# Adapter products in pairs between other TensorE work, ones-products behind the first weighing, and loads behind the row of maxima

## The chip, the cores and the metric

One core of a Trainium2 chip runs the whole program in one launch. The metric is the device time of an execution in microseconds (us), lower is better. The program is hand-ordered: each engine (TensorE = PE, VectorE = DVE, ScalarE = ACT, GpSimd = POOL, SyncE = SP, which issues DMAs) runs its own list of instructions in the order in which it was written, and semaphores are the only thing that holds one list back for another.

## The reference, cut

A transformer block on x of 4 x 512 x 512 in fp32: layer norm, attention of 16 heads of 32 with low-rank adapters (rank 16) on the four projections, then layer norm and a gated feed-forward layer with 2:4 sparsification.

```python
def lora_linear(x, W, b, Bm, Am):
    out = jnp.einsum('bld,od->blo', x, W) + b
    upd = jnp.einsum('blr,or->blo', jnp.einsum('bld,rd->blr', x, Bm), Am)
    return out + SCALING * upd                       # SCALING = 8 / 16
...
q, k, v = (split_heads(lora_linear(x, W, b, Bm, Am)) for each of q, k, v)
attn = jax.nn.softmax(jnp.einsum('bhqd,bhkd->bhqk', q, k) * SCALE, axis=-1)
out = lora_linear(merge_heads(jnp.einsum('bhqk,bhkd->bhqd', attn, v)), Wo, bo, Bo, Ao)
...
x = x + attention(layernorm(x))
h = silu(layernorm(x) @ w_gate) * (layernorm(x) @ w_up)
x = x + sparsify_2to4(h) @ w_down                    # w_gate, w_up: 512 x 2048
```

## The kernel before, in words

**Products in parts.** Every large product is made of three: each operand is split into a high part in a reduced fp32 form and the rest (hi and lo), and a chunk of 128 rows of contraction is hi*hi, lo*hi and hi*lo, 128x512 each (L348, L349, L350). The high part is ScalarE's copy (L748), the low part a subtraction by VectorE or GpSimd (L695, L988, L996, L1020, L1036).

**Adapters.** For each of the four matrices the product of its two adapter factors (`lora`, L446: contraction over 16 rows, 128x512, in plain fp32, which runs as two instructions) is made in four chunks c into a PSUM bank, VectorE adds it to the weights (`add_lora`, L1012, `w_raw`), ScalarE makes the high part of the sum and GpSimd or VectorE the low part. Matrices 0 to 3 are q, k, v, o. The factors come by four DMAs that ScalarE issues first of all.

**The start.** TensorE: six adapter products of q and k, the four transposes of the normalised first x (L452, 128x512 each in four pieces), the last two adapter products, the projections of group 0 (q0 and k0, 12 matmuls each), the four adapter products of v, the projections of group 1 (q1, k1), then the maxima of group 0. The adapters of o stand far behind, in group 2, one in each of its units 0, 2, 4 and 6.

**Groups and units.** Attention runs in 16 groups n of four heads; four groups make a batch b, and a group's place in its batch is its slot. A group has 16 units u (4 key tiles x 4 heads). In a unit TensorE makes scores (`scores`, L463: the last row of the 97 carries the negated maxima of the row, from the tile `row_max`), the maxima product of the unit that lies 5 ahead (`maxima`, L476, whose two banks are emptied by VectorE's reduction L1002), and a chunk (three matmuls) of a projection, if one is left for that place: slots 0 and 3 project v, slots 1 and 2 the output (with the residual and the second layer norm behind it), and units 8 to 15 the q and k of group n+3. In each fourth unit it weighs v by the exponentials of the key tile before (`weigh`, L496, eight instructions of 32 columns).

**Sums and reciprocals.** At u = 2 of group n the softmax denominators of group n-1 are made by four products with ones (`sums`, L509, eight instructions, into the bank of the transposes). VectorE inverts them in four reciprocals (L1026) at the units of a table (`RECIP_AT`, by slot), divides at the unit of `NORM_AT` (L1031), and ScalarE and VectorE make the parts `oT` of the result (L1036) a unit or two later.

**The row of maxima.** At u = 12 of group n TensorE transposes the maxima of group n+1 (L485), ScalarE copies them to `row_max` and issues the DMA that lays them into the row of the stack (L788). `scores(n+1, 0)` waits for its landing (`row_loaded`).

**SP's queue.** In each group SP first issues the 12 DMAs that build the stack of group n+2 (L256). In slot 1 of the later batches it then stores two tiles of x after attention (L278, waiting for each), loads the next two tiles of the residual (L274), and the tiles of the next batch's x (L271, two DMAs of 512 KB). In the group n = 13 three loads of feed-forward weights (L281) stand ahead of these.

## Time and profile before

| | us |
|---|---|
| median of 3 executions (1009.63 to 1012.5) | 1012.0 |
| profiled execution | 1010.9 |
| its span on the core | 1009.1 |
| TensorE busy in the span | 971.1 (96%) |
| VectorE, ScalarE, GpSimd busy | 659.4, 357.0, 308.9 |
| mean granted TensorE clock | 0.988 |

TensorE is busy in 96% of the span, so a step counts if it takes time from TensorE's list, if it moves the end of a wait of TensorE, or if it changes the clock that TensorE is granted (the share of the higher of its two levels, 2.4 and 1.2 GHz). The other engines count where TensorE waits for them. The lines of the profile are those of the kernel before; in the changed kernel the numbers shift by a few lines.

### The profile page before, as it was taken

What the parts mean: (1) busy time and instruction counts of PE and PEld (TensorE: products, weight loads), DVE (VectorE), ACT (ScalarE), POOL (GpSimd) and SP (SyncE); (2) the same over time, 40 slices, a digit from 0 to 9 for tenths busy, and PEclk for the clock granted to TensorE, in tenths of its full rate; (3) what the DMA queues carried; (4) which work ended last, traced back from release to release, by engine and by line L of the source; (5) the groups of instructions that cost most, each with busy time, mean ns of one, the idle gap of its engine ahead of it and who ended that gap; (6) DMA issues with size and microseconds to landing.
All of it is one profiled execution on the core that took longest, in us unless ns stands there. A gap on an engine that the chain in (4) does not pass through costs nothing.

```text
span 1009.1 us, 12038 instructions
## 1 busy us (share of the span) xinstructions
PE 971.1 (96%) x4400; PEld 705.2 (70%) x4400; DVE 659.4 (65%) x947; ACT 357.0 (35%) x573; POOL 308.9 (31%) x239
## 2 busy tenths in 40 slices
PE   4999999999999999799999999999999999999997
PEld 2675466556666666456778788888888888888886
DVE  4478788878786878685676665456555655467435
ACT  2235455544554555464322231312322123221120
POOL 4226556766676667867010000000000000000000
PEclk9999899999999999899999999999999999999999
DMA  6363322343234334620020210100201002010012
GB/s 229 74 157 95 74 56 69 82 120 89 68 82 128 86 69 103 186 84 16 28 105 1 79 48 0 42 1 21 63 1 42 1 1 84 0 43 5 38 42 84
DMA packets 27289, 65.41 MB, mean 65 GB/s; under 512 B 4768, under 2 KB 5024, under 8 KB 25440
## 3 DMA queue, kind: packets, MB, share of 16 engines
q1 hardware_dynamic: 26592, 64.25, 22.4%
q8 instruction: 36, 0.59, 0.2%
q10 hardware_dynamic: 640, 0.39, 0.1%
q14 instruction: 21, 0.17, 0.1%
HBM read 31.99 MB, written 7.34 MB: 39 GB/s over the span
## 4 chain that ended last, share of the span: by engine, by line
PE 93%; DVE 2%; DMA 2%; issue 1%; ACT 1%; ACTq 0%
PE bank L348 24%; PE bank L349 23%; PE bank L350 23%; PE bank L496 7%; PE bank L463 6%; PE bank L476 6%; PE bank L446 2%; PE bank L509 2%; PE bank L452 2%; DMA stack<-row_max 1%; DMA lora_raw<-lora_in 1%; DVE neg_max L1002 1%; DVE xnT_lo L988 0%; DVE recip L1026 0%; DVE xn2T_lo L988 0%
## 5 line engine op out<-in xcount | busy, mean ns | idle before, releaser
L1002 DVE TENSOR_REDUCE neg_max<-bank 128x1 f32<-128x512 f32 x256 | 171.7, 676 | 84.1 <-PE bank L476 84.0
L850 ACT ACTIVATE probs<-bank 128x512 f32<-128x512 f32 x256 | 152.5, 598 | 190.6 <-PE bank L463 183.7
L735 POOL TENSOR_TENSOR p_sum<-p_sum,probs 128x512 f32<-128x512 f32 x128 | 173.6, 1379 | 18.0 <-ACT probs L850 16.8
L348 PE MATMUL bank<-xn2T_hi,gu_hi 128*128 128x512 f32 x384 | 149.7, 390 | 0.0
L350 PE MATMUL bank<-xn2T_hi,gu_lo 128*128 128x512 f32 x384 | 149.4, 389 | 0.0
L349 PE MATMUL bank<-xn2T_lo,gu_hi 128*128 128x512 f32 x384 | 149.4, 389 | 0.0
L1158 DVE TENSOR_TENSOR h<-bank,silu 128x512 f32<-128x512 f32 x60 | 41.1, 688 | 154.5 <-PE bank L350 154.3
L735 POOL TENSOR_TENSOR p_sum<-probs 128x512 f32<-128x512 f32 x64 | 83.4, 1321 | 131.8 <-ACT probs L850 131.8
L463 PE MATMUL bank<-stack 97*128 97x512 f32 x256 | 106.4, 416 | 8.2 <-DMA stack<-row_max 8.2
L348 PE MATMUL bank<-dn_hi,hT_hi 128*128 128x512 f32 x256 | 100.6, 393 | 4.1 <-DVE y L1166 2.1
L476 PE MATMUL bank<-stack 96*128 96x512 f32 x256 | 103.2, 405 | 1.2 <-DVE neg_max L1002 1.2
L349 PE MATMUL bank<-dn_lo,hT_hi 128*128 128x512 f32 x256 | 100.2, 392 | 0.0
L907 ACT ACTIVATE silu<-bank 128x512 f32<-128x512 f32 x64 | 38.0, 597 | 175.6 <-PE bank L350 175.6
L350 PE MATMUL bank<-dn_hi,hT_lo 128*128 128x512 f32 x256 | 100.1, 391 | 0.0
L348 PEld LDWEIGHTS bank<-xn2T_hi,gu_hi 128*128 128x128 f32 x384 | 72.1, 188 | 16.8 <-issue 1.7
L350 PEld LDWEIGHTS bank<-xn2T_hi,gu_lo 128*128 128x128 f32 x384 | 72.1, 188 | 15.1
L349 PEld LDWEIGHTS bank<-xn2T_lo,gu_hi 128*128 128x128 f32 x384 | 72.1, 188 | 14.8
L748 ACT ACTIVATE hT_hi<-h 128x2048 fp32r<-128x2048 f32 (+1 forms) x19 | 30.9, 1643 | 141.7 <-PE bank L350 85.1
L463 PEld LDWEIGHTS bank<-stack 97*128 97x128 f32 x256 | 48.8, 191 | 38.5 <-issue 23.6
L496 PE MATMUL bank<-probs,v_sb 128*32 128x512 f32 x512 | 70.8, 626 | 2.6 <-ACT probs L850 1.7
L1026 DVE RECIPROCAL recip<-bank 128x128 f32<-128x128 f32 x64 | 59.7, 941 | 8.3 <-PE bank L509 8.3
L476 PEld LDWEIGHTS bank<-stack 96*128 96x128 f32 x256 | 49.2, 192 | 14.8 <-DVE neg_max L1002 4.0
(110 smaller groups left out, 1565.2 us busy)
## 6 DMA issues: line engine op xcount, KB each, us to landing
stack<-qk_parts SPq DMA_DIRECT2D x192, 128.0 KB, 2.3
gu_raw<-w_gu_in SPq DMA_DIRECT2D x16, 512.0 KB, 3.6
x_in<-x_in SPq DMA_DIRECT2D x8, 512.0 KB, 4.6
x_res<-x_in SPq DMA_DIRECT2D x16, 256.0 KB, 3.0
dn_raw<-w_down_in SPq DMA_DIRECT2D x4, 1024.0 KB, 4.9
x_dram<-x_res SPq DMA_DIRECT2D x12, 256.0 KB, 2.1
x_in<-x_dram SPq DMA_DIRECT2D x6, 512.0 KB, 4.6
y<-x_dram SPq DMA_DIRECT2D x3, 1024.0 KB, 7.1
```

The source lines that it names most:

```text
L348: nc.tensor.matmul(dst, a_hi, b_hi, start=first, stop=False)
L349: nc.tensor.matmul(dst, a_hi, b_lo, start=False, stop=False)
L350: return nc.tensor.matmul(dst, a_lo, b_hi, start=False, stop=last)
L463: nc.tensor.matmul(ps_s[u % 2][:], held[0:STACK + 1, 1, j, kt * P:(kt + 1) * P], held[0:STACK + 1, 0, j, :], start=True, stop=True).then_i ...
L476: nc.tensor.matmul(ps_m[i % 2][:], held[0:STACK, 0, j, t * P:(t + 1) * P], held[0:STACK, 1, j, :], start=True, stop=True).then_inc(m_ready, 1)
L496: mm = nc.tensor.matmul(ps_o[j * HD:(j + 1) * HD, :], v_sb[:, kt, head * HD:(head + 1) * HD], probs[:, kt % 2, j, :], start=kt == 0, stop= ...
L735: nc.gpsimd.tensor_tensor(p_sum[:, j, :], a, probs[:, kt % 2, j, :], ALU.add)\
L850: nc.scalar.activation(probs[:, kt % 2, j, :], ps_s[u % 2][:], ACT.Exp, scale=SCALE)\
L907: nc.scalar.activation(silu[:, j % 2, :], src[:], ACT.Silu).then_inc(silu_done, 1)
L1002: nc.vector.tensor_reduce(neg_max[:, n % 2, i:i + 1], ps_m[i % 2][:], AX.X, ALU.max, negate=True)\
L1026: nc.vector.reciprocal(recip[:, at], ps_x[:, at]).then_inc(recip_done, 1)
L1158: nc.vector.tensor_tensor(h[:, j, :], src, silu[:, j % 2, :], ALU.mult).then_inc(h_ready, 1)
```

## The change

Four edits.

**1. Adapters of q and k.** On TensorE the products of q and k now stand in pairs: q0 k0, two transposes, q1 k1, two transposes, q2 k2, q3 k3. The semaphore on the four loads of factors becomes one for each matrix. VectorE's additions stand between its parts of x in the same way, and it takes the last low part of q's weights over from GpSimd.

**2. Adapters of v and o.** Those of o leave group 2 and stand in pairs with those of v, three pairs behind the first three chunks of q1 and the fourth behind the second chunk of k1. So eight products lie inside the projections of group 1, where four of v stood ahead of them. GpSimd makes all low parts of o at the start (VectorE made them in group 3).

**3. Sums.** The ones-products of group n-1 move from u = 2 to right behind the weighing of u = 4. The reciprocals of slots 0, 2 and 3 move to u = 5 to 8, the division and the `oT` parts behind them to u = 9 to 11 where they stood before that.

**4. Loads behind the row.** In slot 1 SP waits, behind the two stores and ahead of the loads of residual tiles and of the next x, for the row of maxima of the next group to have landed.

```diff
-RECIP_AT = ({3: 0, 4: 1, 5: 2, 6: 3}, {6: 0, 8: 1, 10: 2, 11: 3}, {3: 0, 4: 1, 6: 2, 7: 3}, {3: 0, 4: 1, 5: 2, 6: 3})
-NORM_AT = (7, 14, 8, 7)
+RECIP_AT = ({5: 0, 6: 1, 7: 2, 8: 3}, {6: 0, 8: 1, 10: 2, 11: 3}, {5: 0, 6: 1, 7: 2, 8: 3}, {5: 0, 6: 1, 7: 2, 8: 3})
+NORM_AT = (9, 14, 9, 9)
...
-        ps_lora = [[banks[i] for i in of] for of in ((0, 1, 2, 0), (3, 6, 7, 3), (6, 7, 0, 1), (4, 5, 4, 5))]
+        ps_lora = [[banks[i] for i in of] for of in ((0, 2, 6, 0), (1, 3, 7, 2)) * 2]
...
+                    sp.wait_ge(row_loaded, 16 * (n + 2))
+                    if b:
                         for t in range(2):
                             sp.wait_ge(x2_stored[t], 32 * (b - 1) + 16)
                             load_x_res(b - 1, t + 2)
                     load_x_in(b + 2)
...
+            lora_pair(0, 0)
             pe.wait_ge(consts_ready, 3)
             for t in range(TT):
+                if t == 2:
+                    lora_pair(0, 1)
                 if t >= 2:
                     pe.wait_ge(ln_done, t - 1)
                 transpose_x(0, t, ps_pj[t % 2])
+            lora_pair(0, 2)
+            pe.wait_ge(lora_done[0], 2)
+            lora_pair(0, 3)
...
-            for c in range(KT):
-                lora(2, c).then_inc(lora_ready[2], 1)
             for m in range(2):
                 for c in range(KT):
                     project_q(("qk"[m], 1), c)
+                    if m == 0 and c < KT - 1:
+                        lora_pair(2, c)
+                    if m == 1 and c == 1:
+                        pe.wait_ge(lora_done[2], 2)
+                        lora_pair(2, KT - 1)
...
                     if u % GH == 0 and (n or u):
                         weigh(*((n, u // GH - 1) if u else (n - 1, KK - 1)))
+                    if u == GH and n:
+                        sums(n - 1)
...
-                    if n == 2 and u in LORA_O_PE:
-                        bank_free(("lora", LORA_O_PE[u]))
-                        lora(3, LORA_O_PE[u]).then_inc(pj_ready[LORA_O_PE[u] % 2], 1)
...
-                    if u == 2 and n:
-                        sums(n - 1)
...
-            weight_lo(0)
+            weight_lo(0, range(3))
             weight_lo(1, range(2))
             weight_lo(2)
+            weight_lo(3)
```

The first rows of TensorE's list, from the first adapter product on. Before:

```order
L446 MATMUL bank<-lora_raw 128x512 [waits lora_loaded]
L446 MATMUL bank<-lora_raw 128x512 x5
L452 MATMUL bank<-ident,x_in 128x128 [waits xn_ready,consts_ready]
L452 MATMUL bank<-ident,x_in 128x128 x3
L452 MATMUL bank<-ident,x_in 128x128 [waits xn_ready]
L452 MATMUL bank<-ident,x_in 128x128 x3
L452 MATMUL bank<-ident,x_in 128x128 [waits xn_ready,ln_done]
L452 MATMUL bank<-ident,x_in 128x128 x3
L452 MATMUL bank<-ident,x_in 128x128 [waits xn_ready,ln_done]
L452 MATMUL bank<-ident,x_in 128x128 x3
L446 MATMUL bank<-lora_raw 128x512 [waits lora_done_q]
L446 MATMUL bank<-lora_raw 128x512 [waits lora_done_k]
L348 MATMUL bank<-xnT_hi,w_hi_q 128x512 [waits w_lo_done_q,ln_done]
```

After:

```order
L445 MATMUL bank<-lora_raw 128x512 [waits lora_loaded_q]
L445 MATMUL bank<-lora_raw 128x512 [waits lora_loaded_k]
L451 MATMUL bank<-ident,x_in 128x128 [waits xn_ready,consts_ready]
L451 MATMUL bank<-ident,x_in 128x128 x3
L451 MATMUL bank<-ident,x_in 128x128 [waits xn_ready]
L451 MATMUL bank<-ident,x_in 128x128 x3
L445 MATMUL bank<-lora_raw 128x512 x2
L451 MATMUL bank<-ident,x_in 128x128 [waits xn_ready,ln_done]
L451 MATMUL bank<-ident,x_in 128x128 x3
L451 MATMUL bank<-ident,x_in 128x128 [waits xn_ready,ln_done]
L451 MATMUL bank<-ident,x_in 128x128 x3
L445 MATMUL bank<-lora_raw 128x512 x2
L445 MATMUL bank<-lora_raw 128x512 [waits lora_done_q]
L445 MATMUL bank<-lora_raw 128x512
L347 MATMUL bank<-xnT_hi,w_hi_q 128x512 [waits w_lo_done_q,ln_done]
```

The transposes stand behind two adapter products where six stood, and the rest of the products lies between and behind them.

TensorE's list from the last chunk of k0 into q1. Before (v's four products in one row):

```order
L350 MATMUL bank<-xnT_hi,w_lo_k 128x512
L446 MATMUL bank<-lora_raw 128x512 [waits lora_done_k,lora_done_q]
L446 MATMUL bank<-lora_raw 128x512 x3
L348 MATMUL bank<-xnT_hi,w_hi_q 128x512 [waits pj_free0]
L349 MATMUL bank<-xnT_lo,w_hi_q 128x512
L350 MATMUL bank<-xnT_hi,w_lo_q 128x512
L348 MATMUL bank<-xnT_hi,w_hi_q 128x512
L349 MATMUL bank<-xnT_lo,w_hi_q 128x512
```

After (the two without a further wait are v's and o's second products):

```order
L349 MATMUL bank<-xnT_hi,w_lo_k 128x512
L347 MATMUL bank<-xnT_hi,w_hi_q 128x512 [waits pj_free0,lora_done_k,lora_done_q]
L348 MATMUL bank<-xnT_lo,w_hi_q 128x512
L349 MATMUL bank<-xnT_hi,w_lo_q 128x512
L445 MATMUL bank<-lora_raw 128x512 [waits lora_loaded_v]
L445 MATMUL bank<-lora_raw 128x512 [waits lora_loaded_o]
L347 MATMUL bank<-xnT_hi,w_hi_q 128x512
L348 MATMUL bank<-xnT_lo,w_hi_q 128x512
L349 MATMUL bank<-xnT_hi,w_lo_q 128x512
L445 MATMUL bank<-lora_raw 128x512 x2
```

A pair of products now follows each chunk, and q1 starts where v's four products did.

SP's list in group 13 (slot 1 of the last batch), behind the stack of group 15 and from the loads of feed-forward weights on. Before:

```order
L281 DMA gu_raw<-w_gu_in 128x1024 x3
L278 DMA x_dram<-x_res 128x512 [waits pj_free0]
L278 DMA x_dram<-x_res 128x512 [waits pj_free1]
L274 DMA x_res<-x_in 128x512 [waits x2_stored0]
L274 DMA x_res<-x_in 128x512 [waits x2_stored1]
L271 DMA x_in<-x_dram 128x1024 [waits x2_stored1,x2_stored0,ln_ready]
```

After:

```order
L277 DMA gu_raw<-w_gu_in 128x1024 x3
L274 DMA x_dram<-x_res 128x512 [waits pj_free0]
L274 DMA x_dram<-x_res 128x512 [waits pj_free1]
L270 DMA x_res<-x_in 128x512 [waits x2_stored0,row_loaded]
L270 DMA x_res<-x_in 128x512 [waits x2_stored1]
L267 DMA x_in<-x_dram 128x1024 [waits x2_stored1,x2_stored0,ln_ready]
```

The first load of the residual now waits for the row of maxima as well, and all that follows in SP's list stands behind it.

## Rows read from the trace of the kernel before

**Rows 1.** The chain that ended last, by engine, share of the span.

```profile
PE 93%; DVE 2%; DMA 2%; issue 1%; ACT 1%; ACTq 0%
```

**Rows 2.** TensorE's waits by line: us in total, times, longest.

```profile
PE bank L446 <- DMA lora_raw<-lora_in: 9.8, 1, 9.8
PE bank L463 <- DMA stack<-row_max: 8.2, 4, 5.8
...
PE bank L476 <- DVE neg_max L1002: 1.2, 2, 0.6
```

**Rows 3.** TensorE's timeline at the start: start, duration, instruction, count [idle before].

```profile
9.76 5.49 PE L446 MATMUL bank<-lora_raw 16*128 16x512 f32 x12 [9.76 <-DMA lora_raw<-lora_in]
15.18 1.97 PE L452 MATMUL bank<-ident,x_in 128*128 128x128 f32 x8
...
24.26 2.07 PE L446 MATMUL bank<-lora_raw 16*128 16x512 f32 x2 [2.58 <-DVE w_raw_k L1012]
26.25 0.80 PE L348 MATMUL bank<-xnT_hi,w_hi_q 128*128 128x512 f32 x1
...
29.83 0.63 PE L350 MATMUL bank<-xnT_hi,w_lo_q 128*128 128x512 f32 x1
...
33.95 3.79 PE L446 MATMUL bank<-lora_raw 16*128 16x512 f32 x8
...
42.00 0.39 PE L348 MATMUL bank<-xnT_hi,w_hi_k 128*128 128x512 f32 x1
...
44.74 0.63 PE L476 MATMUL bank<-stack 96*128 96x512 f32 x2
```

**Rows 4.** VectorE's timeline at the start, in the same columns.

```profile
9.92 1.92 DVE L982 TENSOR_SCALAR x_in<-x_in,mv,rstd 128x512 f32<-128x512 f32 x4 [1.22 <-POOL rstd L690]
...
18.42 1.88 DVE L1012 SCALAR_TENSOR_TENSOR w_raw_q<-bank,w_raw_q 128x512 f32<-128x512 f32 x3
```

**Rows 5.** Stretches: busy us of PE, PEld, DVE, ACT, POOL, granted PEclk, DMA share, GB/s.

```profile
34.00:37.60 3.60, 3.60 (x9) 1.35 (x8) 2.64 (x4) 1.97 (x4) 0.74 (x1) 0.98 0.16 35
37.60:41.00 3.40, 3.40 (x9) 2.66 (x9) 0.69 (x1) 1.21 (x2) 3.40 (x4) 0.52 0.88 204
```

**Rows 6.** The same view of group 2, from its first weighing to the next group's.

```profile
109.20:139.40 30.20, 28.30 (x106) 13.62 (x105) 22.77 (x31) 14.33 (x27) 15.98 (x13) 0.83 0.23 53
```

**Rows 7.** ScalarE's timeline: the row of maxima of group 14 is issued.

```profile
419.15 0.51 ACTq L788 DMA_DIRECT2D stack<-row_max  x1
```

**Rows 8.** SP's timeline just ahead of it.

```profile
416.47 0.91 SPq L274 DMA_DIRECT2D x_res<-x_in  x2
417.49 0.84 SPq L271 DMA_DIRECT2D x_in<-x_dram  x2
```

**Rows 9.** TensorE's timeline at the beginning of group 14.

```profile
425.65 0.77 PE L463 MATMUL bank<-stack 97*128 97x512 f32 x1 [5.80 <-DMA stack<-row_max]
...
426.77 1.93 PE L496 MATMUL bank<-probs,v_sb 128*32 128x512 f32 x8
...
430.03 0.40 PE L463 MATMUL bank<-stack 97*128 97x512 f32 x1
```

**Rows 10.** The DMAs of the tile `row_max`, all 16.

```profile
DMA to landing us min/median/max: 1.8/1.8/6.4
```

**Rows 11.** TensorE's timeline around the sums in group 7.

```profile
222.13 0.40 PE L350 MATMUL bank<-w_hi_o,oT_lo 128*128 128x512 f32 x1
222.46 1.07 PE L509 MATMUL bank<-p_sum,ones 128*32 128x512 f32 x8
223.45 0.50 PE L463 MATMUL bank<-stack 97*128 97x512 f32 x1
```

**Rows 12.** VectorE by line: count | busy us, mean ns | idle before.

```profile
L1002 DVE TENSOR_REDUCE neg_max<-bank 128x1 f32<-128x512 f32 x256 | 171.7, 676 | 84.1 <-PE bank L476 84.0
L1026 DVE RECIPROCAL recip<-bank 128x128 f32<-128x128 f32 x64 | 59.7, 941 | 8.3 <-PE bank L509 8.3
...
L1031 DVE TENSOR_TENSOR o_raw<-o_raw,recip 128x512 f32<-128x512 f32 x16 | 20.3, 1271 | 0.1
```

## What the change does to the time: the prediction

> **What bounds the kernel now.** I read the chain that ended last first, then TensorE's waits, then the timeline of the places that the change touches. The chain runs 93% through TensorE [rows 1], so three things count: instructions that TensorE's list loses or gains, waits of TensorE that end at another time, and the clock that it is granted. Its waits are few [rows 2]. Two of them bear on this change: the start, where the first adapter product waits 9.8 us for its factors, and the row of maxima, 8.2 us in four waits, 5.8 of them in one. All costs are set against the profiled execution, 1010.9 us (span 1009.1 and 1.8 around it); the median of the three runs is 1012.0, 0.1% above it.
>
> Three durations serve throughout [rows 3]. A matmul of 512 columns takes 0.23 us at the high clock (12 of them from 42.00 to 44.74) and 0.45 at the low one (8 from 26.25 to 29.83). An adapter product is two instructions: six took 15.18 - 9.76 = 5.42 at the start, 0.90 each; at the low clock one took 26.25 - 24.26 = 1.99, its end included. Eight narrow products (a weighing, or the sums) take about 1.2 with the gaps before and behind them: from 222.46 to 223.45 is 0.99, and about 0.1 on each side stands beyond the usual step [rows 11].
>
> **Part 1, adapters of q and k.** The number of products doesn't change, only their place. The transposes began at 15.18, though the normalised first tile is there at about 9.92 + 0.5 = 10.4 [rows 3, 4]; behind two products instead of six they begin between 10.5 and 11.6. From there stand four transposes (1.97 for two, so 3.9) and six products. At the low clock that is 3.9 + 6 x 1.7 to 1.99 = 14.1 to 15.9, so q0 starts at 24.6 to 26.4, where it started at 26.25. At the high clock throughout it is 2.0 + 5.4 = 7.4, and q0 could start from 19 to 20; then the additions and parts of the weights (0.6 each, from 1.88 for three [rows 4]) follow one another on VectorE, ScalarE and GpSimd and are late next. The rows show the low clock behind a run of adapter products: q0, right behind one, ran its first eight matmuls at 0.45 [rows 3]. I take **-1.5** us, near the low-clock end, with ends of 0 and -6.5.
>
> **Part 2, adapters of v and o.** Before, v's four products and the 24 matmuls of q1 and k1 lasted from 33.95 to 44.74, 10.8 us [rows 3]. Now there are eight products: at the high clock throughout 24 x 0.23 + 8 x 0.90 = 12.7, so +1.9. But in the rows the four products of v were made in a stretch in which TensorE was busy for 3.60 of 3.60 us, and the stretch behind it was granted 0.52, though its matmuls stand back to back [rows 5]; by 42.00 the clock was back [rows 3]. So adapter products, busy as they look, did not hold the clock here. In the new order pairs of them stand behind every three matmuls. I take it that the clock falls behind the second pair and returns within the run of nine matmuls behind the third: 3 + 3 matmuls and four products at the high clock (1.4 + 3.6 = 5.0), three matmuls and a pair at the low one (1.3 + 4.0 = 5.3), nine matmuls at both (5 x 0.45 + 4 x 0.23 = 3.2), a pair and six at the high one (1.8 + 1.4 = 3.2). That is 16.7, so **+5.9**. If the clock is low from the first pair to the end, it is 0.7 + 1.8 + 6 x 1.99 + 21 x 0.45 = 23.9, so +13. The additions, eight at 0.6, keep up with products at 0.9 and more. The last of them, o's fourth, ends some 0.7 behind its product, beside the last six matmuls (1.4), so the maxima don't wait for it. The low parts of o on GpSimd stand behind v's, and nothing reads them before the output projection in batch 1.
>
> The Trainium skill (TensorE: Matmul & The Clock Gate, Part 1: The HAM clock gate) says that the clock follows how busy TensorE has lately been: sustained work releases it, idling throttles it. By that rule interleaving with matmuls leaves no idling, the clock holds, and the part costs +1.9 and not +5.9. The busy 3.60 us that were followed by 0.52 speak against so plain a reading [rows 5].
>
> **Part 2, group 2 without o's adapters.** From weighing to weighing the group lasted 30.2 us at a mean clock of 0.83 [rows 6]: the adapter products, and the waits around them, cost TensorE time and the clock as well. Without them TensorE has 16 scores, 16 maxima and 24 matmuls of q and k, 56 x 0.23 = 12.9, and four weighings and the sums, 5 x 1.2 = 6.0: 18.9. VectorE is longer. It was busy for 22.77 [rows 6]; less four additions of 0.68 that is 20.1. The sums are done at 5 x 2 x 0.23 + 3 x 1.2 = 5.9, since no projection stands in the first half of this group. Ahead of that VectorE can do five maxima and a part of k, 3.7; the other 16.4 come behind, and of them a maximum belongs behind the closing weighing: 5.9 + 16.4 - 0.5 = 21.8. So **-8.4**, with ends of -7 (VectorE is held up once more by two maxima) and -11.3 (TensorE's sum alone).
>
> **Part 3, sums.** Side by side with a weighing the sums spare one pair of gaps, about 0.19 [rows 11], in 15 groups: -2.8 at most. Against it, the reciprocals of slots 0, 2 and 3 stand in four units in a row and the division right behind. Over these five units VectorE has five maxima, four reciprocals and a division, 5 x 0.60 + 4 x 0.87 + 1.27 = 7.8 (a maximum's 0.68 and a reciprocal's 0.94 [rows 12] overlap the next by 0.08), where TensorE with a projection takes 5 x 5 x 0.23 = 5.8. The excess is 2.0. The two banks of maxima let VectorE fall behind by about two units less one reduction, 2 x 1.17 - 0.7 = 1.6. So about 0.4 reaches TensorE in each of three groups of slot 0, about 1.0 in slot 2, where the addition of the output stands among them, and little in slot 3, where they stood as close before: 3 x 0.4 + 3 x 1.0 - 2.8 = +1.4; I take **+1.2**, with ends of -2.8 and +5.
>
> **Part 4, loads behind the row.** The row of group 14 was issued at 419.15 [rows 7], right behind two loads of x_res and two of 512 KB each for x_in [rows 8]; it took 6.4 us where the median is 1.8 [rows 10], and scores started at 425.65, after 5.8 us of waiting [rows 9]. With the loads behind it, it lands at about 421.0 and scores start at 421.1: -4.5. The wait was also followed by the low clock until 430.03: two matmuls, a weighing and three matmuls took 4.4, at the high clock 5 x 0.23 + 1.2 = 2.4, so -2.0. The other three waits share 8.2 - 5.8 = 2.4 us; two of them are in the groups 6 and 10 behind the same kind of loads, -1.6. Sum **-8.1**, ends -6 and -8.5. What is late next: the loads themselves, by up to 5 us. The residual tile is first read by GpSimd and then by VectorE's addition behind the fourth unit of the next group, some 6 to 9 us on, and nothing else on SP's list waits for its place before the end of the group; I cost that at nothing, and at up to 1 us a group in three groups if the cover is gone.
>
> **Sum.** -1.5 + 5.9 - 8.4 + 1.2 - 8.1 = -10.9, so **1000.0**.
>
> **The rivals.** *One: the clock holds through the interleaved adapters.* Part 2 then costs +1.9: 996.0, and down to 991 if the start holds it too. Rows 5 speak against it; for it speaks that matmuls now stand between the products. This is the way the skill's rule on busy time would have it. *Two: the clock is low through the whole stretch*, +13: 1007.1. Against it, nine matmuls in a row brought the clock back before [rows 3]. *Three: the row of group 14 stays late*, because not the loads but the stack's or the weights' DMAs ahead of it filled the queues, so that the new wait does nothing: 1000.0 + 8.1 = 1008.1. For it, SP's loads were issued only 1.7 to 2.7 us ahead of the row. Against it, 15 of 16 rows, with the stack's DMAs ahead of all, landed much sooner. *Four, the slower side: VectorE's backlog behind the moved reciprocals.* If the banks of maxima absorb none of it, because VectorE enters these units behind, TensorE waits 2.0 in each of the 11 groups whose reciprocals moved: +22 - 2.8 in place of +1.2, so 1018. At 1.1 us a group it ends level with before, from 1.4 it is measurably slower. Against it, TensorE waited only 1.2 us for maxima in the whole program [rows 2], with reciprocals in four units running in slots 0 and 3.
>
> **How the numbers follow.** A measurement of this kernel can tell about 0.3%, 3 us, from no change. The forecast (997 to 1004) has 0.48, rival one 0.27, two 0.10, three 0.08, four 0.07. Leaving out four, the upper half of three and the lowest part of one gives 991.5 to 1007.5. Faster than 1007.9: the forecast, one, two and half of three, 0.88; within 0.3%: 0.05; slower: 0.07.
>
> **What would show it.** TensorE's first transposes at 10.5 to 11.6 and q0 at about 25; the stretch of q1 and k1 at 16 to 17 us with a low granted clock in its middle (rival one: 12.7 at the full clock); the first maxima some 4 to 5 us later than 44.74; group 2 at 21.8 with a clock near 1.00; the wait for the row of maxima at 2 us instead of 8.2, with that of group 14 near 1.2; the wait for maxima between 1 and 5 us instead of 1.2 (rival four: 20). The forecast is wrong if group 2 stays above 24, if the row of group 14 lands later than 2.5 us behind its issue, or if the waits for maxima grow beyond 10.

## The result, and the profile after

| | before | after |
|---|---|---|
| median of 4 executions (range), us | 1011.33 (1009.63 to 1012.5) | 984.88 (984.11 to 987.65) |
| ratio, 95% interval | | 0.9745, 0.972 to 0.977 |
| profiled execution / its span, us | 1010.9 / 1009.1 | 984.3 / 982.5 |
| TensorE busy, us | 971.1 | 955.0 |

The forecast was 1000.0, with a range of 991.5 to 1007.5. The change made the kernel 26 us faster, well over twice the gain that I had worked out. Later series of the same kernel gave 990.62 and 989.61 (ratios 0.9789 and 0.9788), so 2.1 to 2.6% is what the change brings; why its executions spread is part of the experiments below.

The page of the changed kernel: busy time, and the chain that ended last by engine, where [rows 1] had TensorE alone at 93%.

```profile
PE 955.0 (97%) x4400; PEld 702.0 (71%) x4400; DVE 649.2 (66%) x944; ACT 356.2 (36%) x573; POOL 317.3 (32%) x242
...
PE 86%; DVE 5%; POOL 5%; issue 2%; ACT 1%; DMA 1%; ACTq 0%; SPq 0%; POOLq 0%
```

The instructions of TensorE are as many as before, yet it is busy for 16 us less. Its waits, in the columns of [rows 2]:

```profile
PE bank L445 <- DMA lora_raw<-lora_in: 4.2, 1, 4.2
PE bank L451 <- DVE x_in L987: 3.2, 1, 3.2
PE bank L475 <- DVE neg_max L1007: 2.4, 5, 0.7
...
PE bank L462 <- DMA stack<-row_max: 2.1, 2, 1.2
```

The wait for the row of maxima is down from 8.2 to 2.1 as forecast, the one for maxima up by 1.2. The surprise is in the timeline of the start, which answers to [rows 3]:

```profile
4.16 3.90 PE L445 MATMUL bank<-lora_raw 16*128 16x512 f32 x4 [4.16 <-DMA lora_raw<-lora_in]
11.21 1.94 PE L451 MATMUL bank<-ident,x_in 128*128 128x128 f32 x8 [3.15 <-DVE x_in L987]
13.08 2.08 PE L445 MATMUL bank<-lora_raw 16*128 16x512 f32 x4
15.09 1.97 PE L451 MATMUL bank<-ident,x_in 128*128 128x128 f32 x8
16.99 3.78 PE L445 MATMUL bank<-lora_raw 16*128 16x512 f32 x8
20.70 0.80 PE L347 MATMUL bank<-xnT_hi,w_hi_q 128*128 128x512 f32 x1
...
29.90 1.13 PE L445 MATMUL bank<-lora_raw 16*128 16x512 f32 x4
...
31.84 1.13 PE L445 MATMUL bank<-lora_raw 16*128 16x512 f32 x4
...
39.68 0.70 PE L475 MATMUL bank<-stack 96*128 96x512 f32 x2
```

Read the counts: a pair of adapter products, four instructions, takes 1.13 us at 29.90, and 2.08 at 13.08 where the clock is low. In [rows 3] a product alone, two instructions, took 2.07 at the low clock. **Two products of different matrices take as long as one.**

The table sets the two traces side by side, stretch by stretch (starts of TensorE's instructions; groups counted from weighing to weighing):

| stretch | before | after | difference | forecast |
|---|---|---|---|---|
| to the start of q0 | 26.25 | 20.70 | -5.6 | -1.5 |
| q0 and k0 | 7.70 | 8.41 | +0.7 | 0 |
| start of q1's part (with v's block) to the first maxima | 10.79 | 10.57 | -0.2 | +5.9 |
| group 2, units 0 to 12 | 24.26 | 15.43 | -8.8 | -8.4 |
| rows of groups 14, 6 and 10 | | | -6.5 - 2.1 | -8.1 |
| sums and reciprocals, all other quarters of the groups | | | -2.5 | +1.2 |

The rest, -1.6, lies behind the groups, where both kernels run the same instructions: behind a wait of 2.14 us near the end, TensorE's next matmuls stood 0.43 apart in the profile of the kernel before and 0.23 apart in this one. Later profiles of the changed kernel lost these 1.6 as well, so they aren't the work of the change.

In group 2 the sums now stand against the first weighing:

```profile
103.78 1.06 PE L495 MATMUL bank<-probs,v_sb 128*32 128x512 f32 x8
...
107.98 1.06 PE L495 MATMUL bank<-probs,v_sb 128*32 128x512 f32 x8
108.87 1.04 PE L508 MATMUL bank<-p_sum,ones 128*32 128x512 f32 x8
...
125.16 1.06 PE L495 MATMUL bank<-probs,v_sb 128*32 128x512 f32 x8
```

From weighing to weighing the group lasts 125.16 - 103.78 = 21.4 us, where [rows 6] had 30.2 and the forecast 21.8. The rows of maxima, in the columns of [rows 10]:

```profile
DMA to landing us min/median/max: 1.8/1.8/2.5
```

### The profile page after: what moved, and what is told of

Read it like the earlier page. It is cut to its first block, busy times and chain, and to the rows that moved or that the text cites. A ratio compares the mean times of both kernels' runs of the same rounds, so it can differ in the third digit from the quotient of the medians.

```text
span 982.5 us, 12043 instructions
## 1 busy us (share of the span) xinstructions
PE 955.0 (97%) x4400; PEld 702.0 (71%) x4400; DVE 649.2 (66%) x944; ACT 356.2 (36%) x573; POOL 317.3 (32%) x242
## 4 chain that ended last, share of the span: by engine, by line
PE 86%; DVE 5%; POOL 5%; issue 2%; ACT 1%; DMA 1%; ACTq 0%; SPq 0%; POOLq 0%
PE bank L347 23%; PE bank L348 22%; PE bank L349 22%; PE bank L495 6%; PE bank L475 5%; PE bank L462 4%; POOL p_sum L743 4%; PE bank L451 1%; PE bank L508 1%; DVE neg_max L1007 1%; PE bank L445 1%; DVE x_in L987 1%; POOL rstd L697 1%; DMA x_in<-x_in 1%; DVE o_raw L1032 1%
## 5 line engine op out<-in xcount | busy, mean ns | idle before, releaser
L743 POOL TENSOR_TENSOR p_sum<-p_sum,probs 128x512 f32<-128x512 f32 x128 | 175.6, 1394 | 16.9 <-ACT probs L857 15.9
L462 PE MATMUL bank<-stack 97*128 97x512 f32 x256 | 103.8, 405 | 2.3 <-DMA stack<-row_max 2.1
L495 PE MATMUL bank<-probs,v_sb 128*32 128x512 f32 x512 | 68.2, 604 | 3.0 <-DVE xnT_lo L993 2.0
```

The source lines that it names most:

```text
L462: nc.tensor.matmul(ps_s[u % 2][:], held[0:STACK + 1, 1, j, kt * P:(kt + 1) * P], held[0:STACK + 1, 0, j, :], start=True, stop=True).then_i ...
L495: mm = nc.tensor.matmul(ps_o[j * HD:(j + 1) * HD, :], v_sb[:, kt, head * HD:(head + 1) * HD], probs[:, kt % 2, j, :], start=kt == 0, stop= ...
L743: nc.gpsimd.tensor_tensor(p_sum[:, j, :], a, probs[:, kt % 2, j, :], ALU.add)\
```

## The experiments

Every kernel below is the changed kernel with one edit, timed beside the kernel before on the same chip. The ratio is to that, with its 95% interval. The changed kernel itself has 0.9745 in its first series and 0.979 in the two later ones, on other chips. The times expected in the first eight experiments set out from the first series, 985, and most were measured 2 to 5 us higher. So what a part is worth is read from the traces first, and each trace is one execution.

### What a pair of products costs

**Two of one matrix at each place.** The products stay where they are, only which two stand together changes.

```diff
+SAME = (((2, 0), (2, 1)), ((3, 0), (3, 1)), ((2, 2), (2, 3)), ((3, 2), (3, 3)))
...
-                        lora_pair(2, c)
+                        for mm_, cc in SAME[place]:
+                            lora(mm_, cc).then_inc(lora_ready[mm_], 1)
...
```

> The changed kernel, with the eight adapter products of v and o at the same four places inside q1 and k1, but two of one matrix at each place (v0 v1, o0 o1, v2 v3, o2 o3) instead of one of each. Theory A (products of two matrices read different partitions of the factors' tile and run side by side in the array, two of one matrix can't): each place goes from 1.05 us to about 1.9, so q1's start to the first maxima goes from 10.6 to about 14.0 at the high clock, and the time from 985 to 988.5 (up to 992 if the longer places also bring the clock down). Rival B (a product costs 0.53 at the high clock, whichever matrix it is of, and what was gained is the clock): 10.6 us and 985 as in the changed kernel.

Measured: 993.9 us (0.9832, 0.9797 to 0.9868). TensorE's timeline at the four places, and the stretch around the third (columns of [rows 5]):

```profile
29.17 1.98 PE L446 MATMUL bank<-lora_raw 16*128 16x512 f32 x4
...
31.97 2.16 PE L446 MATMUL bank<-lora_raw 16*128 16x512 f32 x4
...
35.64 3.78 PE L446 MATMUL bank<-lora_raw 16*128 16x512 f32 x4
...
43.49 2.16 PE L446 MATMUL bank<-lora_raw 16*128 16x512 f32 x4
```

```profile
35.60:43.40 7.80, 7.80 (x14) 3.97 (x13) 2.13 (x3) 1.95 (x3) 3.79 (x4) 0.50 0.41 95
```

The same four instructions take 1.98 instead of 1.13 at the high clock, by nothing but the matrix that they belong to. Theory A holds, rival B falls. The longer places also brought the low clock (0.50), so the stretch to the first maxima grew from 10.6 to 18.7, more than the 14 of the theory. The time lies above the 992 expected too; the profile also lost 4.1 us in group 2, by the hold-up described further down. The factors of matrix m lie on the 16 partitions from 32m on, so the two products of a pair read different partitions. The Trainium skill (TensorEngine Tiling (Array Packing), Key Properties) states that tiles of the array "operate independently" and can work in parallel; the rows 1.13 and 1.98 agree.

**The four pairs in one block ahead of q1.**

```diff
+            for c in range(KT):
+                lora_pair(2, c)
             for m in range(2):
                 for c in range(KT):
                     project_q(("qk"[m], 1), c)
-                    if m == 0 and c < KT - 1:
-                        lora_pair(2, c)
...
```

> The changed kernel, with the four pairs of v and o in one block ahead of q1, where the kernel before had v's four products alone. Theory A (the pairing saves, the place doesn't): the block takes 4 x 1.05 = 4.2 at the high clock, the stretch to the first maxima 9.7 to 10.8, the time 984 to 985.5. Rival C (matmuls between the pairs are what keeps the clock): behind the block the clock falls as it did before, some nine matmuls at 0.45 instead of 0.23, the stretch takes 12 to 13, the time is 987.

Measured: 989.04 us (0.9781, 0.9745 to 0.9816). TensorE's block, and the stretch behind it:

```profile
28.43 2.84 PE L445 MATMUL bank<-lora_raw 16*128 16x512 f32 x12
31.86 1.43 PE L445 MATMUL bank<-lora_raw 16*128 16x512 f32 x4 [0.58 <-DVE w_raw_v L1012]
```

```profile
33.20:36.00 2.80, 2.80 (x9) 2.21 (x8) 1.59 (x3) 2.25 (x4) 2.80 (x3) 0.51 0.53 122
```

Three pairs take 2.8 us at the high clock, 0.95 each; the fourth waits 0.6 for the addition that frees its bank, and behind the block the clock fell as it did before [rows 5]. The stretch, 28.43 to 40.06, is 11.6: half-way between the two theories. So pairing is what saves (eight products for 4.8 us, their wait included, where v's four took 3.7), and the place is worth about 1 us. That is a difference of one profile; in time the block can't be told from the changed kernel (0.9789 and 0.9788 in its later series). The time is above both expectations; the profile lost 5.4 us in group 2, by the same hold-up.

### The parts, undone one by one

**The start as before.** Six adapter products, four transposes, q3 and k3, behind all four loads.

```diff
-            lora_pair(0, 0)
+            for m in range(4):
+                pe.wait_ge(lora_loaded[m], 16)
+            for c in range(KT - 1):
+                for m in range(2):
+                    lora(m, c).then_inc(lora_ready[m], 1)
...
```

> The changed kernel with the first part undone: six adapter products of q and k, four transposes, q3, k3, and the first product waits for all four loads of factors. If the start gained by its order: q0 starts at 26.2 instead of 20.7 and all behind it is 5.5 later, 990.4. If later waits (the parts of k's weights, the stacks) would have taken most of it back: q0 at 26.2 but the first maxima less than 3 us later, 987 to 988.

Measured: 992.63 us (0.9819, 0.9781 to 0.9856). q0 started at 25.98, 5.3 later. The first maxima came at 47.74, 8.1 later than in the changed kernel, since the clock also fell between the pairs:

```profile
34.82 1.13 PE L445 MATMUL bank<-lora_raw 16*128 16x512 f32 x4
...
39.16 2.08 PE L445 MATMUL bank<-lora_raw 16*128 16x512 f32 x4
...
45.18 1.13 PE L445 MATMUL bank<-lora_raw 16*128 16x512 f32 x4
```

```profile
39.10:41.20 2.10, 2.10 (x6) 0.54 (x5) 0.12 (x1) 0.78 (x2) 1.27 (x1) 0.50 0.58 133
```

Nothing of the start was taken back later. In time the part shows less: 2 to 3 us against the later series of the changed kernel, 7.8 against its first. The middle row is my forecast's low clock, in the kernel in which I had not put it: the clock does fall in the interleaved stretch in some profiles (here, in the next experiment, without the wait for the row, and with the oT parts moved, further down), and holds in others.

**The changed order, behind all four loads.**

```diff
+            for m in range(4):
+                pe.wait_ge(lora_loaded[m], 16)
             lora_pair(0, 0)
```

> The changed kernel in its order, but the first adapter product waits for all four loads of factors, as before (about 9.8 us instead of 4.2). If the order made the gain of the start: the first pair runs from 9.8 to 11.7 at the low clock, the transposes start 0.5 later than now, the time is 985.5. If the earlier first product made it: q0 starts some 5 us later, 990.

Measured: 989.12 us (0.9799, 0.976 to 0.9839); the first pair ran at 9.78, the transposes at 11.79, q0 at 21.31, 0.6 later than in the changed kernel (its first maxima 2.2 later, by the low clock again). So the 5.6 of TensorE's first wait (9.8 to 4.2) that the change seems to win is hardly worth anything: the transposes wait for the normalised x in either case. The order made the gain.

**v and o as before.** v's products alone ahead of q1, o's in group 2 (the reverse of the diff above, with o's low parts on VectorE in group 3).

> The changed kernel with the second part undone: v's four products alone ahead of q1, o's one each in units 0, 2, 4 and 6 of group 2. If o's products and the waits around them cost what the two traces say, the three quarters from unit 0 of group 2 on go from 15.4 back to 24.3 us, the stretch of q1 and k1 stays at 10.8 (10.6 now), and the time is about 994. If most of that was the low clock that comes in group 2 by chance (the experiment with one matrix at a place and the one with a block had it there without o's products, 4 to 5 us), these quarters vary, and without it they are 19 to 20: 989.

Measured: 994.58 us (0.9841, 0.9805 to 0.9878). TensorE's timeline, v's block and two of o's:

```profile
28.78 4.58 PE L450 MATMUL bank<-lora_raw 16*128 16x512 f32 x8
...
116.85 1.12 PE L450 MATMUL bank<-lora_raw 16*128 16x512 f32 x2
...
120.83 2.07 PE L450 MATMUL bank<-lora_raw 16*128 16x512 f32 x2 [1.72 <-DVE w_raw_o L1026]
```

Units 0 to 12 of group 2 took 26.3 instead of 15.4, 10.9 more. Four products alone are 6 us here, the waits for banks and the clock (0.50 from 112 to 116) the rest. By the traces the part is worth 9 to 11 us in group 2. In time it shows as 9.7 us against the first series of the changed kernel, and as 4 to 5 against the later ones.

**Sums and reciprocals as before** (units, table and oT places of the kernel before).

> The changed kernel with the third part undone: sums at unit 2, reciprocals, division and parts where they stood. If it is the place beside the weighing that saves, each quarter pair with sums (12.58 now in slots 2 and 3) is 12.9 again, 0.33 more, 15 groups, 988 to 989.5. If my forecast for VectorE's backlog holds and only its size was off, the slots differ: slot 2 gains from the undoing, slot 0 a little, and the time is within 1 us of 985.

Measured: 987.07 us (0.9776, 0.9741 to 0.9811). By the trace, the two quarters around the sums took 12.91 instead of 12.58 in slots 2 and 3, 15.59 instead of 15.12 in slot 1; summed over the groups 1.5 us more than in the changed kernel, since group 2 took 0.8 less and group 15 0.7 less. But in time it was no slower than the changed kernel's later series. That contradiction is taken up below.

**The sums alone back at unit 2.**

```diff
-                    if u == GH and n:
-                        sums(n - 1)
...
+                    if u == 2 and n:
+                        sums(n - 1)
```

> The changed kernel with the sums alone back at unit 2, the reciprocals and what follows them where the change put them. If the place beside the weighing saves: two quarters around the sums take 12.9 in slots 2 and 3 instead of 12.58, as with all of part three undone, 2 to 4 us more in sum; GpSimd no longer waits for the sums. If the reciprocals' place brought the gain: 12.6, and no difference.

Measured: 988.61 us (0.9773, 0.975 to 0.9797), beside the changed kernel's 990.62 in the same series. The quarters took 12.90 (7.04 and 5.86) again, so it is the place beside the weighing that saves the 0.33, not that of the reciprocals; and again the time doesn't show it. Over the groups this kernel lost 3.5 us, so the later reciprocals cost about 2.0 of what the place saves. In 1.2 of that TensorE waits for maxima, 0.4 in each of the groups 4, 8 and 12, here as in the changed kernel, and not with all of the part undone.

**No wait for the row.**

```diff
-                    sp.wait_ge(row_loaded, 16 * (n + 2))
```

> The changed kernel without SP's wait for the row of maxima. If the loads ahead of the row made it late, the row of group 14 lands 5 to 7 us behind its issue, scores wait 4 to 6 us and the low clock follows, the rows of groups 6 and 10 cost 1.5 together: 992 to 994. If something else made it late (the stack's or the weights' DMAs, or the place in time that the change has moved), the rows stay as they are now, at about 1.8: 985.

Measured: 998.45 us (0.9893, 0.9852 to 0.9934). The landing of the 16 rows, and the wait of group 14 in TensorE's timeline:

```profile
DMA to landing us min/median/max: 1.8/1.8/6.5
```

```profile
417.15 0.77 PE L460 MATMUL bank<-stack 97*128 97x512 f32 x1 [5.95 <-DMA stack<-row_max]
```

The loads ahead of the row are the cause, as the forecast had it; rival three is out. The waits for rows are 9.6 in all. The time is above the 992 to 994 expected: of the 20 us that this profile lost against the changed kernel's first, 11.2 stand around the rows of groups 6, 10 and 14, 4.0 in group 2 (the hold-up below), and 1.5 to 1.6 each at the start, in group 15 and at the end.

### Why the changed kernel spreads

**The changed kernel again.**

> The changed kernel itself, timed again beside the three below. In three of nine profiles with the moved sums, VectorE's division in group 2 took 3.76 us instead of 1.3, beside additions that GpSimd ran back to back, and the low clock followed, 4 to 5 us in all. Theory D: this comes by chance in a third of the executions, so they range from 984 to 990. If it came only with the edits of those three kernels: all within 984 to 986.

Measured: 990.62 us (989.59 to 991.06; 0.9789, 0.9767 to 0.9811), nearly 6 us above its first series. Neither expectation came: not a third of the executions but all four lie at 989.6 to 991.1. Its profile has the long division, and lost 5.3 us in group 2 and 1.6 near the end against the first profile. VectorE and GpSimd in group 2:

```profile
116.53 3.75 DVE L1032 TENSOR_TENSOR o_raw<-o_raw,recip 128x512 f32<-128x512 f32 x1
```

```profile
114.72 5.01 POOL L743 TENSOR_TENSOR p_sum<-p_sum,probs 128x512 f32<-128x512 f32 x4
```

GpSimd's run ends at 119.73, VectorE's division at 120.28, 0.55 behind it, about the time that the division takes without a neighbour (its shortest is 0.68). In the profile of the pairs in a block the division also ended 0.55 behind the run (120.94 and 120.39). Of the eleven profiles taken up to here with the sums behind the weighing (those of the next kernel and of its warmed sister included), six have one instruction of VectorE over 3.7 us in group 2, and in each of the six it ended 0.55 behind GpSimd's run; neither of the two with the sums at unit 2 has one. I put this down to the part that moved the sums: GpSimd must not begin the next group's running sums before the ones-products have read the last ones, and now waits for that. GpSimd's longest waits, before and after:

```profile
POOL p_sum L735 <- ACT probs L850: 148.6, 56, 26.7
```

```profile
POOL p_sum L743 <- PE bank L508: 75.6, 13, 7.2
```

So it starts late and then runs without a break, beside the division, which has moved back too. The traces don't show that this is the reason. With the sums and reciprocals as before, GpSimd began these additions only 1.6 us sooner and also ran without a break from 110.17 to 121.04, with the division (1.34) and an oT part beside it, and neither was held to the end of the run. GpSimd and VectorE in group 2 of that kernel:

```profile
113.88 7.16 POOL L742 TENSOR_TENSOR p_sum<-p_sum,probs 128x512 f32<-128x512 f32 x5
```

```profile
116.83 1.82 DVE L1036 SCALAR_TENSOR_TENSOR oT_lo<-o_raw,bias,oT_hi 128x512 fp32r<-128x512 f32 x1
```

Six in eleven against none in two can also be chance. Where VectorE is held up, maxima are late (here TensorE waits 2.36 us for one at 120.94), and the low clock follows: 0.50 from 121 to 125, and two quarters of 6.0 took 8.8 and 8.5. The Trainium skill (SBUF — State Buffer, Who interferes with whom) says that a VectorE instruction with two inputs from SBUF contends with a GpSimd instruction that reads SBUF, and calls the ports that they share an exclusive lock. The 3.75 beside 5.01 agrees; that in other executions the same division takes 1.3 beside the same additions shows that who loses is not fixed by the program.

**The division and one oT part moved to group 3,** where GpSimd has nothing to do.

```diff
-                    if n and u == NORM_AT[slot]:
+                    if n and n != 2 and u == NORM_AT[slot]:
                         normalise_o(n - 1)
+                    if n == 3 and u == 1:
+                        normalise_o(1)
+                    if n == 3 and u == 3:
+                        oT_lo_part(1)
...
```

> The changed kernel, with the division and the oT part of group 1 moved from units 9 to 12 of group 2 to units 1 to 3 of group 3, where GpSimd has no additions (it waits for the sums at unit 4). Theory D: the division takes 0.7 us, none takes over 2, group 2 lasts 23 us or less in every execution, and the median is 0 to 2 us under the changed kernel's with less spread. If the loss comes in group 2 for another reason (its clock, with little work in units 0 to 7): the spread stays as it is.

Measured: 989.2 us (0.9776, 0.975 to 0.9803); not told apart from the changed kernel. The hold-up went to the next such instruction, the oT part that I had left there:

```profile
116.99 4.42 DVE L1039 SCALAR_TENSOR_TENSOR oT_lo<-o_raw,bias,oT_hi 128x512 fp32r<-128x512 f32 x1
```

```profile
114.58 6.28 POOL L743 TENSOR_TENSOR p_sum<-p_sum,probs 128x512 f32<-128x512 f32 x5
```

It ends at 121.41, GpSimd's run at 120.86, 0.55 apart once more. So it is the neighbour and not the division.

**Both oT parts and the division out of that stretch,** with the changed kernel and the undone sums once more on the same chip.

```diff
+                    if n == 2 and u == 2:
+                        oT_lo_part(0)
...
```

> The changed kernel itself, as the measure for the three beside it. From the profiles so far: 984 to 986 where group 2 has no long division, 989 to 991 where it has one.

> The changed kernel with the sums, reciprocals and divisions as before, beside the changed kernel on the same chip. Theory E (the moved sums save 2 to 3 us in the quarters, but make GpSimd start late and run without a break beside VectorE's division in group 2, which costs 4 to 5 us in about half of the executions): its times lie between 985 and 989 with no instruction of VectorE over 2.3 us in group 2, its median within 2 us of the changed kernel's. If the moved sums are a plain gain: 2 to 3 us slower than the changed kernel.

> The changed kernel with both oT parts and the division moved out of GpSimd's unbroken additions of group 2: part 0 to unit 2 of group 2, ahead of the sums, division and part 1 to units 1 to 3 of group 3. Theory E: no instruction of VectorE over 2.3 us in groups 2 and 3, group 2 within 23.1 us, the time 984 to 986 and 2 to 5 us under the changed kernel where that has the long division. If any other instruction of VectorE is held up in its place, or group 2 loses the clock for another reason: as the changed kernel.

Measured: the changed kernel 989.61 (987.09 to 991.46; 0.9788, 0.9761 to 0.9814), the sums undone 987.32 (0.9774, 0.9747 to 0.9802), the parts moved 987.32 (0.9769, 0.9741 to 0.9797). With the parts moved, VectorE in group 3:

```profile
131.65 0.68 DVE L1036 TENSOR_TENSOR o_raw<-o_raw,recip 128x512 f32<-128x512 f32 x1
...
133.44 0.74 DVE L1041 SCALAR_TENSOR_TENSOR oT_lo<-o_raw,bias,oT_hi 128x512 fp32r<-128x512 f32 x1
```

No such instruction took over 1.82, and group 2 lasted 21.45 from weighing to weighing, within the 23.1 of theory E. The time misses the 984 to 986 expected. It is 2.3 us under the changed kernel's, but the intervals overlap, and this profile lost 3 us at the start instead, to the low clock between the pairs (a pair of 2.08 at 33.79). The changed kernel's own profile in this series had no long division, and is its fastest execution (987.09); whether the slower ones have it was not seen. It is above the 984 to 986 expected of such an execution: against the first profile it lost 1.6 us in the first quarter of group 14 and 1.6 near the end, each with matmuls 0.43 apart in place of 0.23. So the hold-up is one of several things that spread this kernel. Theory E's last point holds in both series: the sums undone are not slower. By the traces the moved sums and reciprocals save 1.5 us over the groups, in both profiles without them. The hold-up costs 4.0 to 5.4 in the four profiles in which it fell on the division, and 1.3 in the two in which it fell on an oT part. That the moved sums bring it about is not shown.

### The clock of the start

**Matmuls on ones** in TensorE's idle time ahead of the transposes, their results unused.

```diff
+            warming(N1)
             lora_pair(0, 0)
+            warming(N2)
...
```

> The changed kernel with 6 + 14 matmuls on a tile of ones (bf16, 128x512, results unused) in TensorE's idle time ahead of and behind the first pair of adapter products, meant to have the clock high when the first transposes come. If the clock is what the start lacks: the transposes take 1.0 instead of 1.97 for two, a pair of products 1.05 instead of 2.0, q0 starts at 17 to 18.5 instead of 20.7 and its matmuls take 0.23 instead of 0.43; the first maxima 4 to 6 us earlier than 39.7, the time 979 to 981. If the additions and parts on VectorE, ScalarE and GpSimd are late next: q0 and k0 wait for parts of weights, 1 to 3 us gained, 982 to 984. If the adapter products bring the clock down again at once: 985.

> The same with matmuls on a tile of ones in TensorE's idle time at the start, 6 ahead of and 11 behind the first pair of adapter products (with 14 behind, the first maxima came at 38.3 instead of 39.7, and k0 waited 1.3 us for GpSimd's part of k). Expected: the transposes at 11.1, the first maxima at 37.7 to 38.3, 1.4 to 2 us under the kernel with the moved division. If the clock then falls at another place that it held before: no gain.

> The same with the matmuls on ones at the start (6 and 11). Expected: the first maxima at 38.4 instead of 39.3, and the sum of both gains, 983 to 985. If the clock falls somewhere else for it: as the kernel with the parts moved.

Measured: on the changed kernel alone (6 and 14 of them) 989.22 us (0.9784, 0.9741 to 0.9826); with the division moved (6 and 11) 985.35 (0.9740, 0.9714 to 0.9766), beside 990.62 for the changed kernel; with all parts moved 985.18 (983.12 to 986.37; 0.9745, 0.972 to 0.977), beside 989.61. TensorE's start in the last:

```profile
12.69 1.16 PE L454 MATMUL bank<-ident,x_in 128*128 128x128 f32 x8
13.78 1.13 PE L448 MATMUL bank<-lora_raw 16*128 16x512 f32 x4
...
18.49 0.50 PE L350 MATMUL bank<-xnT_hi,w_hi_q 128*128 128x512 f32 x1 [0.49 <-DVE xnT_lo L1006]
```

Transposes and pairs run at the high clock, and q0 starts 2.2 earlier. Then parts of the weights are late: TensorE waits 1.9 for GpSimd's of k. In the profiles the first maxima came at 38.34, 38.45 and 40.18 (the last with the low clock again, ahead of the first pair). Where the clock held, that is 0.6 to 1.3 us earlier than the 39.0 to 39.7 of the changed kernel, at the low end of the second expectation. On the changed kernel alone the time is far above the 982 to 984 expected; its profile lost 1.6 in group 15 and 3.1 behind the groups. Both combined kernels were 4 to 5 us faster than the changed kernel beside them, in the first of the two series with intervals that don't overlap. They are the fastest versions of those series. How much of that is the matmuls on ones and how much the parts moved is not shown; the profile with the division moved still has an oT part of 4.40.

## Why the prediction was wrong

**The price of an adapter product was the step that failed.** The prediction took 0.90 us each "at the high clock" from six products, and v's four in 3.7 seemed to confirm it. The two numbers are the same for different reasons. The six stood alternately, q, k, q, k, and ran as three pairs at the low clock, 1.81 a pair; v's four stood alone at the high clock, 0.93 each. The rows that I had quoted held the contradiction: one product alone took 1.99 at the low clock [rows 3], over twice what each of the six took, and the matmuls of q0 right behind ran at the low clock too. I explained the 1.99 by the clock and never asked which clock the six had had.

With pairs at what they measured (1.05 and 2.0) and my own assumption for the clock, part 1 comes to about -5.3 and the stretch of q1 and k1 to 1.4 + 2.1 + 1.3 + 2.0 + 3.2 + 1.05 + 1.4 = 12.5, +1.7, and the whole to about 992. So the price is about 8 of the 15.7 us between the forecast and the profiled execution. The clock that held between the pairs is another 1.9, the sums are 3.7, and the matmuls near the end, which have nothing to do with the change, 1.6.

- *Part 1*, -1.5 forecast, -5.6 measured. Six products at 1.7 to 1.99 were summed as 10 to 12 us; they run as three pairs of 1.9 to 2.0. The low clock was right, and behind it q0 and k0 took 0.7 more. That -5.6 lies near the -6.5 that I had given to the high clock is luck: the clock was low.
- *Part 2 at q1 and k1*, +5.9 forecast, -0.2 measured. Eight products are four pairs of 1.05, 4.2, and not 7.2 (at the high clock) or 9.4 (at both). The falling clock, which I made the forecast, was not in this profile; where it came, in other kernels, it cost 1.6 to 3.1. Rival one, in which the clock holds, described the clock and mispriced the products just as much: 996.
- *Part 2 at group 2*, -8.4 forecast, -8.8 measured: right in size, and VectorE's order set it as described.
- *Part 3*, +1.2 forecast, -2.5 in the quarters. The pair of gaps that is spared is 0.33 and not 0.19, and the waits for maxima grew by 1.2 in all, where I had reckoned 4: the 0.4 in the groups of slot 0 came (0.40, 0.37 and 0.38), the 1.0 in the groups 6, 10 and 14 didn't. What I left out is the other user of the same tile: GpSimd waits for the moved sums. Whether the hold-up in group 2, which some executions pay, comes of that is open.
- *Part 4*, -8.1 forecast, -8.6 measured; the run without the wait confirms the cause.
- *The rivals*: three is refuted by the run without the wait. Four didn't come as I described it (waits for maxima 2.4, not 20), though VectorE's backlog behind the moved reciprocals does hold maxima up when GpSimd runs beside it. Its break-even was summed wrongly: by its own terms it ends level with before at 1.35 us a group and not 1.1, and is measurably slower from 1.6. Two, a low clock through the whole stretch, is what the experiment with two of one matrix came near to.

The range failed because the forecast and the rivals on the clock all used the same wrong price, so its ends did not span it.

## What to carry to other kernels

Before a duration is used as the price of an instruction, look for a second row of the same instruction under other neighbours and at the other clock; two rows that agree may do so for different reasons. The products with 16 rows of contraction were cheapest here next to one on other partitions: order such products in pairs before looking for a better place. When an instruction that frees a tile is moved, follow the tile's next writer as well, on whatever engine it is, and see beside what it will then run.

## What the runs showed of the hardware

- Two fp32 products of 16 rows of contraction on different partition groups took 1.13 us together, two on the same group 1.98 (high clock), and 2.08 and 3.78 at the low one. One alone took 1.12 and 2.07.
- A VectorE instruction with two operands in SBUF was held for 3.75 and 4.42 us beside an unbroken run of GpSimd additions and ended 0.55 behind it in each of six profiles; in others the same instruction took 1.3 beside the same additions.
- The same stretch of pairs and matmuls was granted 1.00 in one execution and 0.50 in the middle in another, 1.6 to 3.1 us longer. A single profile can't price such a step.
- The granted-clock column can't be relied on at the start: from 20.7 to 25.5 it reads 1.00, where matmuls stood 0.43 us apart, nearly twice their later 0.23.
